# Small VectorE copies written as reductions, one weight split a step later, and two activation tables loaded ahead

**Profile.** How to read it: one execution, slowest core, us unless ns; L and a number is a source line. 1 busy time by engine, 2 the same in 40 slices (tenths; PEclk the granted TensorE clock), 3 DMA queues, 4 the chain that set the end, 5 groups by cost and what they waited for, 6 DMA issues and landing times.

```text
span 1934.0 us, 31568 instructions
## 1 busy us (share of the span) xinstructions
PE 1830.8 (95%) x11740; PEld 1675.5 (87%) x11740; DVE 1455.1 (75%) x2404; ACT 855.9 (44%) x1312; POOL 832.3 (43%) x462
## 2 busy tenths in 40 slices
PE   7999999999999999998899999999999999998977
PEld 6898998989898989897798989898989899897755
DVE  2268778787878787877679787878787887877456
ACT  3435454444445454445344444544454545443332
POOL 3326354353535353536434353535353635435452
PEclk9999999999999999999899999999999999999988
DMA  4611001010101010102221010101010010102410
GB/s 155 222 44 29 36 21 42 0 64 0 64 0 64 0 64 0 53 1 92 98 82 64 0 64 0 64 0 64 0 60 3 21 42 21 44 1 82 159 50 19
DMA packets 21816, 91.26 MB, mean 47 GB/s; under 512 B 2947, under 2 KB 2947, under 8 KB 19213
## 3 DMA queue, kind: packets, MB, share of 16 engines
q1 hardware_dynamic: 21773, 90.67, 13.5%
HBM read 82.40 MB, written 8.26 MB: 47 GB/s over the span
## 4 chain that ended last, share of the span: by engine, by line
PE 81%; DVE 8%; issue 5%; DMA 2%; ACT 2%; POOL 1%; SPq 0%; DVEq 0%; ACTq 0%
PE banks L1052 23%; PE banks L1053 23%; PE banks L1054 23%; PE banks L1142 8%; PE banks L1144 4%; DVE p_sb L869 3%; DMA stage<-wq 1%; DVE v_lo L806 1%; POOL cx_lo L431 1%; DVE p_sb L877 0%; POOL wv_lo L431 0%; DVE turned L887 0%; DVE mx L814 0%; DMA stage<-wv 0%; ACT v_hi L591 0%
## 5 line engine op out<-in xcount | busy, mean ns | idle before, releaser
L469 POOL TENSOR_TENSOR pt<-p_sb,pt 125x896 fp32r<-125x896 f32 x192 | 419.3, 2184 | 337.0 <-ACT pt L616 337.0
L1052 PE MATMUL banks<-wv_hi,cx_hi 128*125 128x256 f32 x1536 | 432.0, 281 | 2.1 <-DVE v_lo L806 2.1
L1053 PE MATMUL banks<-wv_lo,cx_hi 128*125 128x256 f32 x1536 | 430.7, 280 | 0.0
L1054 PE MATMUL banks<-wv_hi,cx_lo 128*125 128x256 f32 x1536 | 430.1, 280 | 0.0
L1052 PE MATMUL banks<-cx_hi,wk_hi 128*128 128x500 f32 (+1 forms) x832 | 327.3, 393 | 8.8 <-ACT w_sb L605 4.8
L1053 PE MATMUL banks<-cx_lo,wk_hi 128*128 128x500 f32 (+1 forms) x832 | 325.1, 391 | 0.0
L1054 PE MATMUL banks<-cx_hi,wk_lo 128*128 128x500 f32 (+1 forms) x832 | 325.0, 391 | 0.0
L431 POOL TENSOR_TENSOR cx_lo<-stage,cx_hi 128x1000 fp32r<-128x1000 f32 (+2 forms) x105 | 266.2, 2565 | 56.8 <-ACT cx_hi L545 47.5
L1052 PEld LDWEIGHTS banks<-wv_hi,cx_hi 128*125 128x125 f32 x1536 | 285.0, 186 | 4.5 <-DVE v_lo L806 2.7
L475 POOL TENSOR_TENSOR w_sb<-w_sb 128x224 f32<-128x224 f32 x64 | 42.6, 666 | 568.2 <-ACT w_sb L605 568.2
L1053 PEld LDWEIGHTS banks<-wv_lo,cx_hi 128*125 128x125 f32 x1536 | 284.7, 185 | 1.3
(11 more groups left out here) (146 smaller groups left out, 3580.0 us busy)
## 6 DMA issues: line engine op xcount, KB each, us to landing
stage<-ctx SPq DMA_DIRECT2D x96, 500.0 KB, 4.4
stage<-wq SPq DMA_DIRECT2D x8, 1024.0 KB
stage<-wo SPq DMA_DIRECT2D x8, 1024.0 KB
q_dram<-qo SPq DMA_DIRECT2D x4, 896.0 KB, 8.0
o_dram<-qo SPq DMA_DIRECT2D x4, 896.0 KB, 3.5
qo<-q_dram SPq DMA_DIRECT2D x4, 896.0 KB, 4.7
qo<-o_dram SPq DMA_DIRECT2D x4, 896.0 KB, 5.8
stage<-wk SPq DMA_DIRECT2D x2, 1024.0 KB
```

The lines of the kernel that those rows point to most:

```text
L469: nc.gpsimd.tensor_tensor(third_of(pt_lo, j), third(j), third_of(pt_hi, j).bitcast(F32), ALU.subtract).then_inc(p_lo_done, 1)
L1052: nc.tensor.matmul(dst, ah, bh, start=first, stop=False)
L1053: nc.tensor.matmul(dst, ah, bl, start=False, stop=False)
L1054: return nc.tensor.matmul(dst, al, bh, start=False, stop=last)
```

**Old kernel.**

| what | value |
|---|---|
| time, median of 3 executions | 1934.25 us (1932.22 to 1939.58) |
| the profiled execution: its time, its span | 1935.74 us, 1934.0 us |
| busy: TensorE, VectorE, ScalarE, GpSimd | 1830.8, 1455.1, 855.9, 832.3 us |
| the chain that ended last: TensorE, VectorE, ScalarE | 81%, 8%, 2% of the span |
| L869, copy of 32x14, 132 times | 139.2 us; one has a median of 163 ns, at most 6025 ns |
| L887, copy to 128x448, 33 times | 21.2 us; one has a median of 394 ns, at most 8601 ns |
| L826, copy of 32x7, 256 times; L835, copy to 128x224, 64 times | 50.1 us; 24.7 us |
| L877, reduction to 32x14 from 32x56, 132 times | 31.5 us; median 241 ns, at most 249 ns |

**Computes.**

```python
def _L0_xattn_ref(query, value, wq, wk, wv, wo):
    HQ, HKV, D = (32, 8, 128)
    REP = HQ // HKV
    key = value
    ...
    q = (query @ wq).reshape(b, tq, HQ, D)
    k = (key @ wk).reshape(b, tk, HKV, D)
    v = (value @ wv).reshape(b, tk, HKV, D)
    k = jnp.repeat(k, REP, axis=2)
    v = jnp.repeat(v, REP, axis=2)
    q = q * (1.0 / jnp.sqrt(jnp.asarray(D, q.dtype)))
    scores = jnp.einsum('bqhd,bkhd->bhqk', q, k)
    probs = jax.nn.softmax(scores, axis=-1)
    out = jnp.einsum('bhqk,bkhd->bqhd', probs, v).reshape(b, tq, HQ * D)
    return out @ wo
...
x = x + jnp.tanh(g_xattn[0]) * _L0_xattn_ref(_layernorm(x), ctx_4096, wq, wk, wv, wo)
x = x + jnp.tanh(g_ffn[0]) * _L0_ffn_ref(_layernorm(x), ...)   # w2(silu(w1 x) * (w3 x)), each w with a rank-2 addition
```

**Change tried.** Four groups of `tensor_copy` on VectorE become `tensor_reduce` over an axis of length one. The split of the second group's value weights (`wv_hi`, `wv_lo`) moves from step p = 2 to step p = 3 on ScalarE and GpSimd, and TensorE waits for it at the next values phase. Near the end the four square roots of the second layer norm are interleaved with the splits of the feed-forward's operands, and a square root and a hyperbolic tangent of old numbers are added, whose results nothing reads.

```diff
@@ GpSimd, body
                         for q in range(PARTS):
                             ctx_lo(L_SWITCH + 1 + q, SLOT[L_SWITCH + 1 + q], q)
+                    elif p == 3 and then == NEXT_GROUP:
                         lo_part(L_SWITCH + 1 + PARTS, SLOT[L_SWITCH + 1 + PARTS], W4, wv_hi[:, :], wv_lo[:, :])
@@ ScalarE
-            layernorm_std(0)
+            for t in range(NT):
+                layernorm_std(0, t)
...
+                    if p == 3 and then == NEXT_GROUP:
+                        hi_part(L_SWITCH + 1 + PARTS, W4, wv_hi[:, :])
                     if p % 2 == 1:
                         take_w(s)
                         continue
...
-                    if p == 2 and then == NEXT_GROUP:
-                        hi_part(L_SWITCH + 1 + PARTS, W4, wv_hi[:, :])
...
             nc.scalar.activation(tgate[:, :], gates[:, :], ACT.Tanh).then_inc(gate_ready, 1)
+            nc.scalar.activation(std[0:TT, :], std[0:TT, :], ACT.Sqrt)
...
             hi_part(L_FFN, HID, w1h)
             hi_part(L_FFN + 1, HID, w3h)
+            layernorm_std(1, 0)
+            layernorm_std(1, 1)
             hi_part(L_FFN + 2, HID, b1_rows, rows=LAST3 + 4)
-            layernorm_std(1)
+            layernorm_std(1, 2)
             hi_part(L_FFN + 3, HID, b3_rows, rows=LAST3 + 4)
+            layernorm_std(1, 3)
             hi_part(L_FFN + 4, 2 * len(HCH), a2h[:, 0:2 * len(HCH)])
+            nc.scalar.activation(gates[:, :], gates[:, :], ACT.Tanh)
@@ VectorE, spread_max
-                    ins = nc.vector.tensor_copy(all_mx[0:32, q * RB:(q + 1) * RB], quad_mx[q * 32:(q + 1) * 32, :])
+                    ins = nc.vector.tensor_reduce(all_mx[0:32, q * RB:(q + 1) * RB],
+                                                  quad_mx[q * 32:(q + 1) * 32, :].unsqueeze(2), AX.X, ALU.max)
...
-                nc.vector.tensor_copy(spread, row_mx[:, :].unsqueeze(2).to_broadcast([128, RB, 32])).then_inc(max_step, 1)
+                wide = row_mx[:, :].unsqueeze(2).unsqueeze(3).to_broadcast([128, RB, 32, 1])
+                nc.vector.tensor_reduce(spread, wide, AX.X, ALU.max).then_inc(max_step, 1)
@@ VectorE, sums_gather and sums_invert
-                    ins = nc.vector.tensor_copy(all_rs[0:32, q * 2 * RB:(q + 1) * 2 * RB],
-                                                quad_rs[q * 32:(q + 1) * 32, :])
+                    ins = nc.vector.tensor_reduce(all_rs[0:32, q * 2 * RB:(q + 1) * 2 * RB],
+                                                  quad_rs[q * 32:(q + 1) * 32, :].unsqueeze(2), AX.X, ALU.add)
...
-                nc.vector.tensor_copy(turned[:, :].rearrange("p (b n) -> p b n", n=32),
-                                      row_rs[:, :].unsqueeze(2).to_broadcast([128, 2 * RB, 32])).then_inc(sum_step, 1)
+                wide = row_rs[:, :].unsqueeze(2).unsqueeze(3).to_broadcast([128, 2 * RB, 32, 1])
+                nc.vector.tensor_reduce(turned[:, :].rearrange("p (b n) -> p b n", n=32), wide, AX.X,
+                                        ALU.add).then_inc(sum_step, 1)
@@ TensorE, body
+                    if p == 0 and g == 1:
+                        pe.wait_ge(split_done, L_SWITCH + 2 + PARTS)
                     if p % 2 == 0:
                         values(it * 2 + p // 2, p // 2, s)
-                    if p == 3 and then == NEXT_GROUP:
-                        pe.wait_ge(split_done, L_SWITCH + 2 + PARTS)
```

More of the change, by code:

```diff
@@ L550, in take, with layernorm_std @@
                 nc.scalar.activation(dst, src, copy).then_inc(use_hi, 1)
[L552 to L555, removed]
-            layernorm_std(0)
+            def layernorm_std(i, t):
+                act.wait_ge(var_ready, i * NT + t + 1)
+                nc.scalar.activation(std[0:TT, t:t + 1], std[0:TT, t:t + 1], ACT.Sqrt).then_inc(std_ready, 1)
+            for t in range(NT):
+                layernorm_std(0, t)
             hi_part(L_WQ[0], W4, wq_hi[0])
```

**Estimate beforehand.** The prediction took TensorE to bound the kernel, busy 1830.8 of 1934.0 us, with only its waits to win. It summed 53 + 6 + 6 = 65 us off 1934.25, so 1869 us, range 1859 to 1885 us.

**Outcome.** Run time went down by 5.1%.

The changed kernel took 1834.07 us (median of 4 executions, 1832.27 to 1834.94) against 1933.24 us before: a ratio of 0.9486 with a 95% interval of 0.9453 to 0.952, so 5.1% faster. The forecast was 1869 us, 1859 to 1885: the direction held, the gain was 99 us where 65 were counted.

What follows compares the result with a forecast made beforehand.

Steps and rivals of the forecast that it cites:

- the copy, and not VectorE, is held up beside GpSimd: Second values phase: four L869 copies take 8.61 us beside GpSimd's subtractions; as reductions, about 1.0 us at most.
- 15 phases were held and not 16: Second values phase of a batch: 7.6 us of delay was to go from each of some 16 phases.
- TensorE gets back only its waits, 53 us,: TensorE, busy 1830.8 of 1934.0 us, can win only waits; 53 of the 57.0 us for `v_lo` were counted.
- the value weights' later split is worth 6 us: Second group's value weights, split one step later: removes the 4.8 us wait for `w_sb` and a neighbouring one, 6 us counted.
- the loaded tables and the earlier square root are worth 6 us: Near the end: first root avoids the 5.88 us `b1` load wait, 1.28 us tangent table load goes; 6 us counted.
- the last wait for `v_lo` goes too: Part of the 53 us counted from TensorE's 57.0 us in 28 waits for `v_lo`.
- the larger spread grows from 0.39 to 0.60 us off TensorE's path: The larger spread on VectorE, 448 results, as a reduction: may grow from 0.39 to 0.60 us without delaying TensorE.

**Why the prediction was right in direction and short in size.**

The main cause of the measured outcome is the gather of the row sums on VectorE. Its four small copies were held up beside GpSimd's back-to-back subtractions, 8.61 us for what takes 0.65 us as reductions beside the same subtractions. TensorE then found its PSUM banks not yet free, waited, and ran at a fallen clock behind the wait. With that gather alone as reductions the kernel took 1868.67 us against 1930.9 us; with all four groups of copies as reductions and nothing else changed, 1855.33 us against 1931.31 us; the whole change takes 1834.07 us. Of the 34 us by which the forecast of 65 us fell short, some 23 lie in the reductions (76 us where 53 were counted) and some 9 in the other two parts (21 us where 12 were counted); the two add up to 32 and not 34, as each kernel is set against the executions of the kernel before that were taken with it.

**That the copy, and not VectorE, is held up beside GpSimd** was right: the four copies took 8.61 us, the four reductions 0.65 us. The kernel before shows the hold ending with GpSimd's work. At one gather the first copy took 5.97 us and ended together with a row of three subtractions, two copies took 0.34 us while GpSimd was idle for 0.35 us, and the last one took 2.27 us beside the next subtraction. In the last such phase GpSimd was idle when the copies came, and all four took 0.68 us, so 15 phases were held and not 16:

```profile
1228.89 5.97 DVE L869 COPY p_sb<-p_sb 32x14 f32<-32x14 f32 x1
...
1234.88 0.34 DVE L869 COPY p_sb<-p_sb 32x14 f32<-32x14 f32 x2
...
1227.86 6.98 POOL L431 TENSOR_TENSOR cx_lo<-stage,cx_hi 128x1000 fp32r<-128x1000 f32 x3
1235.18 2.29 POOL L431 TENSOR_TENSOR cx_lo<-stage,cx_hi 128x1000 fp32r<-128x1000 f32 x1 [0.35 <-ACT cx_hi L545]
...
1743.13 0.68 DVE L869 COPY p_sb<-p_sb 32x14 f32<-32x14 f32 x4
...
1746.05 4.73 POOL L431 TENSOR_TENSOR cx_lo<-stage,cx_hi 128x2048 fp32r<-128x2048 f32 x1 [3.22 <-ACT cx_hi L545]
```

The Trainium skill says as much in "SBUF — State Buffer", section "Who interferes with whom": a copy can run in a mode that takes the ports which VectorE shares with GpSimd, and a `tensor_reduce` on trn2 never contends. The trace agrees: 8.61 us for the copies, 0.65 us for the reductions. The same section has a second case, an instruction with two SBUF inputs against a GpSimd instruction that reads SBUF; it agrees with a row of the kernel after, the product at line 909, which usually takes 0.38 us and took 6.90 us beside two GpSimd subtractions of 9.37 us:

```profile
1653.68 6.90 DVE L909 TENSOR_TENSOR qo<-w_sb,rinv 128x224 f32<-128x224 f32 x1
...
1650.95 9.37 POOL L431 TENSOR_TENSOR cx_lo<-stage,cx_hi 128x2048 fp32r<-128x2048 f32 x2 [3.22 <-ACT cx_hi L546]
```

**That TensorE gets back only its waits, 53 us,** was the step that failed. The prediction took its 1830.8 us of busy time as fixed. They were not: the same 11740 matmuls were busy 1789.5 us after. Over the whole kernel TensorE's idle time fell by 61 us, from 103.2 to 42.1 us, close to the 65 us of the forecast; the other 41.3 us are busy time, which the forecast put at nothing. Each late bank cost the wait, 2.9 to 3.4 us in a plain batch, and behind it about 4 us in which TensorE was granted close to 1.2 of its 2.4 GHz, which lost some 1.7 us, and in some batches twice that; the rest of the 5.5 us that a plain batch became shorter is what the listed waits leave out. That the late bank is enough for this was shown with copies out of the way: three added reductions of 7.78 us together held VectorE in the same 15 phases of the changed kernel, and it took 1914.98 us in place of 1834.07 us, at a mean clock of 0.976. That the clock's fall costs by itself was shown with two such reductions, 5.8 us together: with the same 1.4 us of waits a batch took 99.90 us at full clock and 101.35 us where the clock fell. In "TensorE: Matmul & The Clock Gate", section "HAM oscillation — how this bites in real kernels", the Trainium skill tells of waits between groups of matmuls that bring the slow clock back each time, at a price of half the slow time. The trace of the kernel before agrees: the mean clock was below full in each of the 15 timed batches (0.94 to 0.98), and the 4 us at a mean of 0.57 lost 1.7 us. With the 1.4 us of waits, in three pieces, the clock fell in three of 12 plain batches only.

**That the value weights' later split is worth 6 us** was too little, since it was priced in the kernel before, by the 4.8 us wait for `w_sb` there and a neighbouring one. The batch at the switch became 17.7 us shorter. With all the reductions alone the wait for `w_sb` grew to 8.5 us, as TensorE came earlier to a copy that stood behind the load of the value weights, and this batch fell from 115.8 to 113.0 us only, at a clock of 0.94; with the split moved as well it took 98.1 us at full clock. These last 14.9 us are 10.6 us of TensorE's idle time and 4.3 us of its busy time, so the slow clock was left out here too. The two parts that are not reductions gave 11 us (6 to 17 us) with the copies in place and 21 us with the reductions.

**That the loaded tables and the earlier square root are worth 6 us** came out near. Beside the kernel with all reductions alone, the stretch from the last timed batch to the end became 6.5 us shorter, from 192.9 to 186.4 us. The first root no longer waits for a load, and the load ahead of the tangents moved into idle time.

**That the last wait for `v_lo` goes too,** 5.4 us of the 53, did not come true. It came of a held spread copy; the copy went, and the product at line 909 behind it was held in its place, so that TensorE has a wait of 8.2 us there. That the total of TensorE's idle time still came near the forecast of 65 us is in part luck, as two misses went opposite ways: with all reductions alone it fell by 46 us where 53 were counted, and by a further 15 us with the other two parts, where 12 were counted.

**That the larger spread grows from 0.39 to 0.60 us off TensorE's path** was right: it takes 0.62 us, and plain batches have no wait left.

**What to carry to other kernels.**

When TensorE's wait is priced, look also at the granted clock in the microseconds behind it: here waits of about 3 us cost 5.5 us a batch, and a busy time of 95% was not a floor. A small VectorE copy from SBUF to SBUF beside a busy GpSimd can be written as a reduction over an axis of length one; for 32x14 it costs nothing (154 ns against 163 ns for a copy that is not held), for the 128x448 spread 0.62 us against 0.39 us. The copies behind it must go too: with the gather alone rewritten, the spread copy behind it was held for 3.13 us, and with all rewritten, once, the product at line 909. Parts of a change that act on one chain need not add up: with the earlier waits gone the wait behind the next group's weights grew from 4.8 to 8.5 us, and the parts beside the reductions gave 21 us with them where they gave 11 us (6 to 17 us) without.

**What had not been expected of the hardware.**

- A single held copy waited for more than the GpSimd instruction it met: of the four at one gather one took 5.97 us, while the GpSimd instructions beside it took 2.3 us each. Had it been held for one of them alone, some 2.4 us would have been the most. In the phase at the switch of the kernel before it was otherwise: three of the four copies took 2.2 to 2.3 us each. What decides between the two stays open.
- Waits as listed are short of what they cost: three waits of 1.4 us together made a batch 2.3 us longer (99.9 us against 97.6 us) with the clock at full.
- The same short waits, 1.4 us in three pieces, brought the clock down in three of 12 plain batches and not in the others; what decides it stays open.
